# A turn of the next unit's input moved ahead of a wait, and a set of masks made in pieces

### What does this kernel compute?

```python
def h_bitlinear(x, w):
    xq = act_quant(fwht(x))      # Hadamard transform, then 8-bit per token
    wq = weight_quant(w)         # ternary
    return jnp.einsum('bsh,oh->bso', xq, wq)

x = x + jnp.tanh(g_xattn[0]) * xattn(_layernorm(x), ctx_512, ctx_512)
h = _layernorm(x)
gate = h_bitlinear(h, w_gate)                     # 512 -> 2048
up = h_bitlinear(h, w_up)
x = x + jnp.tanh(g_ffn[0]) * h_bitlinear(silu(gate) * up, w_down)   # 2048 -> 512
```

### Which lines change?

In `transform` the turn of the next unit's first batch (`first_turn(batch(nxt, 0), 0)`), which stood behind the first product of step 0, is placed at the head, ahead of the wait for the unit's last hidden block (`h_done`). It waits there for the gate block that last read its PSUM bank (`gs_done`). On VectorE the masks of `group_masks`, made behind gate stage 0 in one piece, are made in five pieces behind blocks 9 to 13 of that stage, and one wait is left at the old place.

```diff
             def quantise_input(u, step):
 
                 for tb in range(UB):
-                    if step == FIRST_TURN[tb]:
+                    if tb > 0 and step == FIRST_TURN[tb]:
                         first_turn(batch(u, tb), tb)
                     if step == FIRST_HAD[tb]:
                         first_had(batch(u, tb))
...
             def transform(u, nxt):
 
+                if nxt is not None:
+                    reach(pe, sem("gs_done"), u.times(NC, NC - 1))
+                    first_turn(batch(nxt, 0), 0)
                 reach(pe, sem("h_done"), u.times(NC, NC))
                 for s in range(18):
                     if s < 16:
...
-            def group_masks():
-
-                dve.wait_ge(sem("const_in"), 16 * 5)
-                dve.tensor_reduce(cz[:, 4, 0:UB], gmt[:, :, :], AX_X, ALU.max).then_inc(sem("g_masks"), 1)
-                dve.wait_ge(sem("g_masks"), 1)
-                for b in range(1, UB):
-                    dve.tensor_tensor(g_any, g_any, gmt[:, b, :], ALU.add).then_inc(sem("g_masks"), 1)
-                    dve.wait_ge(sem("g_masks"), b + 1)
-                dve.tensor_copy(g_block, cz[:, 4, 0:UB]).then_inc(sem("g_masks"), 1)
-                dve.wait_ge(sem("g_masks"), UB + 1)
+            def group_masks(k):
+
+                if k == 0:
+                    dve.wait_ge(sem("const_in"), 16 * 5)
+                    dve.tensor_reduce(cz[:, 4, 0:UB], gmt[:, :, :], AX_X, ALU.max).then_inc(sem("g_masks"), 1)
+                elif k < UB:
+                    dve.wait_ge(sem("g_masks"), k)
+                    dve.tensor_tensor(g_any, g_any, gmt[:, k, :], ALU.add).then_inc(sem("g_masks"), 1)
+                else:
+                    dve.wait_ge(sem("g_masks"), UB)
+                    dve.tensor_copy(g_block, cz[:, 4, 0:UB]).then_inc(sem("g_masks"), 1)
 
...
                             dve.tensor_copy(su[:, 0, :], ps[0:NG, G_PLACE, 0:T8]).then_inc(sem("f_su"), 1)
                         if ob == 8:
                             down_scale()
+                        if 9 <= ob < 10 + UB:
+                            group_masks(ob - 9)
                     else:
                         if ob < 3:
                             peak(prev, 5 + ob)
...
             gates_and_chain(Index(None, 0), None)
-            group_masks()
+            dve.wait_ge(sem("g_masks"), UB + 1)
             dve.wait_ge(sem("x1_done0"), NB)
             dve.wait_ge(sem("x1_done1"), NB)
```

### What did one profiled run look like?

One profiled execution on the slowest core, in us unless ns is written; L12 is line 12 of the kernel. 1 busy time (PEld: TensorE's weight loads), 2 busy tenths in 40 slices (PEclk: granted clock), 3 DMA queues, 4 the chain that ended last, 5 costly groups with the idle time before them and its releaser, 6 DMA issues.

```text
span 457.5 us, 8973 instructions
## 1 busy us (share of the span) xinstructions
PE 446.1 (98%) x3070; PEld 284.9 (62%) x3088; DVE 383.8 (84%) x712; ACT 293.3 (64%) x522; POOL 215.4 (47%) x331
## 2 busy tenths in 40 slices
PE   9999999999999999989999999999999999999997
PEld 8655555455555435468844569954468974489664
DVE  5889998788888759879998967999885999888991
ACT  3489887678878789877747417653616763757560
POOL 4355456989898554655005844202936300940000
PEclk9999999999999999999999999999999999999999
DMA  7999220121013041000200650100461110152076
GB/s 243 322 349 342 77 52 13 24 60 25 13 29 108 17 144 64 1 1 14 24 11 1 116 151 21 23 12 0 85 151 41 24 24 1 31 104 52 1 151 217
DMA packets 68183, 35.90 MB, mean 78 GB/s; under 512 B 50288, under 2 KB 62960, under 8 KB 68144
## 3 DMA queue, kind: packets, MB, share of 16 engines
q1 hardware_dynamic: 67408, 34.48, 29.0%
q10 hardware_dynamic: 736, 0.92, 0.7%
HBM read 19.26 MB, written 4.19 MB: 51 GB/s over the span
## 4 chain that ended last, share of the span: by engine, by line
PE 67%; POOL 10%; DVE 9%; issue 8%; ACT 5%; DVEq 0%; POOLq 0%; ACTq 0%
PE ps L896 16%; PE ps L948 11%; PE ps L622 7%; PE ps L971 6%; PE ps L644 5%; PE ps L687 4%; PE ps L960 3%; PE ps L962 3%; DVE wst L1499 2%; PE ps L704 2%; PE ps L839 2%; PE ps L652 2%; PE ps L602 2%; PE ps L832 1%; DVE few L1285 1%
## 5 line engine op out<-in xcount | busy, mean ns | idle before, releaser
L896 PE MATMUL ps<-wst 128*128 128x512 bf16 x499 | 111.1, 379 | 1.6 <-issue 0.7
L1325 DVE TENSOR_REDUCE reg<-ps 128x4 f32<-128x512 f32 x128 | 81.6, 681 | 20.8 <-PE ps L644 19.1
L586 POOL TENSOR_TENSOR reg_rest<-reg_rest,z_sc 128x1024 f32<-128x1024 f32 x24 | 48.3, 2048 | 83.1 <-DVE z_sc L1550 83.1
L896 PEld LDWEIGHTS ps<-wst 128*128 128x128 bf16 x512 | 49.4, 98 | 59.7 <-issue 1.3
L1052 ACT ACTIVATE reg<-ps 128x512 f32<-128x512 f32 x116 | 62.9, 597 | 25.5 <-PE ps L652 25.2
L644 PE MATMUL ps<-reg 32*128 32x256 f32 x512 | 73.4, 400 | 0.3 <-ACT reg L1079 0.2
L622 PE MATMUL ps<-reg 32*128 32x512 f32 x232 | 70.1, 639 | 0.0
L1188 ACT ACTIVATE wst<-wst 128x512 f32<-128x512 f32 x64 | 40.0, 626 | 46.4 <-DVE wst L1494 46.1
L948 PE MATMUL ps<-had_f,wst 128*128 128x128 f32 x512 | 67.1, 275 | 1.2 <-DVE wst L1499 1.2
L948 PEld LDWEIGHTS ps<-had_f,wst 128*128 128x128 f32 x512 | 64.1, 191 | 4.3 <-DVE wst L1499 1.7
L1218 ACT CAST y_split<-ps 128x512 fp32r<-128x512 f32 x64 | 37.4, 585 | 33.4 <-PE ps L948 33.4
(11 more groups left out here) (175 smaller groups left out, 745.9 us busy)
## 6 DMA issues: line engine op xcount, KB each, us to landing
wst<-in_w SPq DMA_DIRECT2D x16, 512.0 KB, 8.8
reg<-in_w SPq DMA_DIRECT2D x8, 512.0 KB, 6.4
out<-x_all SPq DMA_DIRECT2D x16, 256.0 KB, 2.1
x_all<-in_x SPq DMA_DIRECT2D x3, 1024.0 KB, 9.2
reg<-in_v SPq DMA_DIRECT2D x4, 256.0 KB, 3.6
reg<-in_k_t SPq DMA_DIRECT2D x28, 32.0 KB, 2.3
x_all<-in_x ACTq DMA_DIRECT2D x1, 512.0 KB, 4.9
reg_rest<-reg SPq DMA_TRANSPOSE x20, 3.1
```

The lines of the kernel that those rows point to most:

```text
L586: pool.tensor_tensor(z, z, sc, ALU.mult).then_inc(sem("z_scaled"), 1)
L896: last = pe.matmul(ps[:, banks[ob % n], :], tern_gu[:, ob // 2, m, j, P * (ob % 2):P * (ob % 2) + P], q1_t[:, j, :], start=(j == 0), stop= ...
L1325: dve.tensor_reduce(neg_max[n % 2][:, g:g + 2, i + m, :], ps[:, row_bank(r, m), :].rearrange("p (g a t) -> p g a t", g=2, a=2), AX_X, ALU. ...
```

### What were the times without the change?

| | before |
|---|---|
| time, median of 3 | 458.91 us (458.81 to 462.49) |
| the profiled execution's own time | 459.26 us |
| span of the profile | 457.5 us |
| TensorE busy | 446.1 us (98%) |
| VectorE busy | 383.8 us (84%) |
| ScalarE busy | 293.3 us (64%) |
| GpSimd busy | 215.4 us (47%) |
| granted TensorE clock, mean | 0.999 |
| chain that ended last | PE 67%, POOL 10%, DVE 9%, issue 8%, ACT 5% |

### Did it help?

New time over old: 1.0143, so slower.

The changed kernel takes 464.02 us (median of 10, 463.75 to 471.17), the kernel before 458.93 us (median of 10): 5.09 us or 1.1% more. The ratio given with an interval is 1.0143, [1.0094, 1.0192]; it lies above the ratio of the medians, 1.011, because some executions of the changed kernel, at 468.4 us and more, had a mean granted clock of 0.989 to 0.993.

The account below looks back on a forecast made before the run. TensorE was taken to bound the kernel, with the order of four engines deciding where the change acts. Twice 1.4 us is 2.8 us, less 0.2 us for small gains: 461.5 us, a 0.6% loss, range 459.3 to 462.9 us.

Parts of the forecast that it names:

- no gain in the first transform: First transform: turn (some 0.65 us) fits TensorE's 1.16 us idle, but GpSimd's tile for the second turn starts no earlier; no gain.
- small gains: First transform: 0.2 us taken off the 2.8 us loss of the other two transforms.
- 1.4 us in each of the second and third transform: Second and third transform: first product behind the turn makes the turned input's copy and GpSimd's chain 1.4 us later each.
- in the gate stage they fall into idle time: Gate stage, VectorE: masks moved there fall into idle time; leaving the old place shortens nothing TensorE waits for.
- The strongest way to the other side: Not slower: slack later in each transform absorbs the delay, the first's head start of about 0.7 us stays; 458.2 us.

### Why was the prediction wrong?

461.5 us was forecast, 459.3 to 462.9; measured were 464.02 against 458.93. Slower was right, but the forecast loss of 2.6 us was half of the 5.1 us measured: the part of the moved turn was forecast well, the part of the masks was put at nothing.

- **Right: no gain in the first transform.** The forecast was that the turn (TensorE's transpose of the next unit's first batch) fits into TensorE's wait for the last hidden block and gives nothing, because ScalarE copies the turned tile only behind the first product's evacuation. With the turn moved alone, first product to second turn took 6.21 us, before 6.22. The 0.2 us that the sum nevertheless took off for small gains were not there.
- **Right: 1.4 us in each of the second and third transform.** There no hidden block is awaited, only GpSimd's tile, and the first product, which used to fill the wait, now stands behind the turn. ScalarE's copy of the turned tile came 2.12 us behind the turn instead of 0.69, and the second turn 1.41 us later in each transform. With the turn moved alone the kernel took 462.21 us, 2.92 more, and from turn to turn lost 1.42 and 1.41 us. With ScalarE's copy put ahead of the evacuation as well the second transform lost 0.95 instead of 1.42 us: about a third of this loss goes with the late copy; the rest stays with TensorE's late product and its evacuation, which no run separates.
- **Wrong, and the step that failed: "in the gate stage they fall into idle time".** The masks were priced at nothing, and they cost 2.2 us. With the masks in pieces alone the kernel took 461.52 us, 2.23 more, and the first product of the first transform came 2.16 us late. Two things were overlooked. First, ScalarE has no gap to make up a delay: from block 10 of the gate stage's 16 on it goes from silu to sign to silu, one block in 1.57 us, so a delay of one block's gate is carried to the last hidden block. VectorE had no idle time behind block 9 (its hidden block ran from 189.74 to 190.42, the gate of block 10 from 190.33), where the first piece, a reduction of 0.67 us, is now made; with that piece alone moved the kernel took 0.58 us more, though VectorE stood idle later. Second, an addition takes 0.28 us only where GpSimd is idle, as at the old place. In the gate stage GpSimd runs eight instructions of 1.12 us back to back on SBUF, and each addition lasted until one of them ended: 0.69, 1.10 and 1.09 us. With the same GpSimd work in instructions half as long and nothing of VectorE changed, the second and third went back to 0.27 us and the stage's delay from 2.17 to 0.89 us. At that length they did fall into idle time and added nothing.
- **The strongest way to the other side** (the delay absorbed later in each transform) did not happen: the 1.4 us of the second transform arrive whole at the third (3.59 us late, then 3.63).

The main cause of the measured 5.1 us is thus double: 2.2 us by the masks and 2.9 us by the turn. Of the masks' 2.2 us, about 0.6 come with the reduction, 0.3 with the first addition, and 1.3 with the second and third; all three additions wait for GpSimd's instructions, and ScalarE's full chain passes the whole delay on. The turn costs 1.4 us in each of the two transforms in which the turn's own input, not the hidden block, comes last. That an addition waits for an SBUF port is the reading of the Trainium skill, "SBUF — State Buffer", section "Who interferes with whom", by which VectorE's second SBUF input comes through a read interface that it shares with GpSimd. The runs do not show the port; they show that the waits follow the length and place of GpSimd's instructions.

### What carries over to other kernels?

Before work is put into an engine's idle time, look at where in the stage that idle time lies and at who waits for the engine's next result: if that one has no gap, a delay is kept, and idle time that comes later does not make it up. Price an operation at the place it moves to, beside what the other engines run there; here a VectorE addition of two SBUF operands took 0.28 us alone and up to 1.10 us beside GpSimd. Work hoisted ahead of a wait can pay only in the turns of the loop in which that wait, and not the work's own input, comes last; here one transform in three, and even there the engine behind it was held by its own order.

### What did the hardware show that was not expected?

- A small VectorE copy is held too: with the turn moved and ScalarE's copy first, 64 x 4 elements from SBUF to SBUF took 0.72 us beside a GpSimd instruction of 0.73 us, and 0.16 us in the kernel before, with GpSimd idle. An addition is let in between two GpSimd instructions that follow at once: in the changed kernel it ended 0.13 us behind the first, and the next took 1.16 instead of 1.13 us.
- A short wait of TensorE can cost time behind it as well. Behind an idle time of 1.83 us (turn moved, ScalarE's copy first) and of 2.05 us (masks in pieces, GpSimd's instructions in halves) the granted clock fell to 0.50, that is 1.2 GHz, for some 3 us; behind 1.74 us (masks in pieces alone) and 2.27 us (masks with the additions as a reduction) it stayed at 1.00 in the profiled execution, so the length of the wait alone does not tell. Eight matmuls with `had_f` took 1.91 us at the lower level and 1.06 at the higher. Windows of the kernel with the turn moved and the copy first (us, busy time by engine, granted clock):

```profile
205.00:206.00 1.00, 0.98 (x6) 0.90 (x7) 1.00 (x2) 0.22 (x1) 0.00 (x0) 0.94 0.02 8
206.00:207.00 1.00, 1.00 (x6) 1.00 (x6) 0.09 (x1) 0.36 (x1) 0.00 (x0) 0.50 0.00 0
...
209.00:210.00 1.00, 1.00 (x8) 0.81 (x8) 0.42 (x1) 0.90 (x2) 0.00 (x0) 0.85 0.00 0
```
